# Graph-attention kernel: GpSimd pauses ahead of every fifth gather, destinations spread from two bf16 digits, target rows picked by fp32 products

**Profiler page.** One profiled execution on the slowest core, in us unless ns is written; L12 is line 12 of the kernel. 1 busy time (PEld: TensorE's weight loads), 2 busy tenths in 40 slices (PEclk: granted clock), 3 DMA queues, 4 the chain that ended last, 5 costly groups with the idle time before them and its releaser, 6 DMA issues.

```text
span 8055.9 us, 124611 instructions
## 1 busy us (share of the span) xinstructions
PE 5230.2 (65%) x35216; PEld 4391.4 (55%) x35216; DVE 4818.7 (60%) x13239; ACT 4456.0 (55%) x10887; POOL 4949.0 (61%) x4933
## 2 busy tenths in 40 slices
PE   5776777767777766666666656666656666566656
PEld 3666666666666545555555545535545555455544
DVE  4555555555555656666666666665666666666666
ACT  3555555555555455555656555545565655565646
POOL 4666666666666456666666666646666666666640
PEclk7777777777677656656666666655676666666666
DMA  4323333233333232222222222232222222222221
GB/s 126 86 79 85 86 86 86 79 84 86 85 87 85 76 84 56 57 56 56 56 55 57 57 54 55 56 93 56 56 57 57 56 56 56 57 56 56 56 53 48
DMA packets 454122, 549.90 MB, mean 68 GB/s; under 512 B 196815, under 2 KB 358549, under 8 KB 446135
## 3 DMA queue, kind: packets, MB, share of 16 engines
q0 software_dynamic: 154752, 327.15, 16.3%
q1 hardware_dynamic: 299319, 222.17, 9.9%
HBM read 491.36 MB, written 57.50 MB: 68 GB/s over the span
## 4 chain that ended last, share of the span: by engine, by line
DMA 35%; POOL 33%; issue 24%; PE 4%; DVE 2%; ACT 1%; POOLq 1%; SPq 0%; DVEq 0%; ACTq 0%
DMA xl_g<-xl_tab,idx 34%; POOL xl_g L654 33%; PE PS L687 2%; PE PS L819 1%; PE PS L686 1%; DVE ea L1089 0%; PE PS L749 0%; PE PS L682 0%; POOLq L649 0%; DMA state<-n_new 0%; POOLq L652 0%; ACT n_hT L855 0%; ACT msg L977 0%; DMA ea<-state 0%; DVE ea L1101 0%
## 5 line engine op out<-in xcount | busy, mean ns | idle before, releaser
L654 POOL DMA_INDIRECT xl_g<-xl_tab,idx x4836 | 4812.7, 995 | 2563.3 <-DMA xl_g<-xl_tab,idx 1308.5
L749 PE MATMUL PS<-msg,S 128*128 128x137 f32 x9672 | 1939.0, 373 | 1176.6 <-DVE msg L1249 1176.4
L749 PEld LDWEIGHTS PS<-msg,S 128*128 128x128 f32 x9672 | 1766.5, 268 | 1308.3 <-issue 1197.4
L1156 DVE TENSOR_TENSOR z<-PS,xl_g 128x528 f32<-128x528 f32 x1302 | 866.9, 666 | 2622.6 <-DMA xl_g<-xl_tab,idx 2610.5
L902 ACT ACTIVATE distT<-PS,neg_p 128x512 f32<-128x512 f32 x1302 | 842.2, 647 | 1751.3 <-PE PS L704 1745.7
L716 PE MATMUL PS<-xr_w,ST 128*128 128x132 bf16 x14508 | 1502.5, 274 | 66.5 <-DVE z L1156 51.4
L877 ACT ACTIVATE dist<-node_row,neg_dst 128x128 f32<-128x128 f32 x4836 | 1534.2, 386 | 0.0
L716 PEld LDWEIGHTS PS<-xr_w,ST 128*128 128x128 bf16 x14508 | 1315.8, 126 | 158.2 <-issue 82.9
L704 PE MATMUL PS<-rel,sel 26*128 26x128 bf16 x4836 | 616.6, 259 | 819.7 <-ACT distT L902 736.3
L704 PEld LDWEIGHTS PS<-rel,sel 26*128 26x128 bf16 x4836 | 334.6, 108 | 1077.7 <-ACT distT L902 843.7
L1163 DVE SCALAR_TENSOR_TENSOR am<-z,att_relu 128x512 f32<-128x512 f32 x1302 | 860.7, 661 | 6.5
(11 more groups left out here) (202 smaller groups left out, 4058.7 us busy)
## 6 DMA issues: line engine op xcount, KB each, us to landing
xl_g<-xl_tab,idx POOLq DMA_INDIRECT x4836, 2.5
ea<-edge_attr SPq DMA_DIRECT2D x62, 1248.0 KB, 6.1
xr_w<-xr_tab SPq DMA_DIRECT2D x186, 99.0 KB
xr_tab<-S SPq DMA_DIRECT2D x30, 495.0 KB, 3.6
dst_r<-dst SPq DMA_DIRECT2D x744, 13.0 KB
node_row<-node_id SPq DMA_DIRECT2D x186, 64.0 KB
xl_tab<-xl_g SPq DMA_DIRECT2D x30, 330.0 KB, 3.6
st_old<-state SPq DMA_DIRECT2D x124, 68.0 KB
```

The source lines that it names most:

```text
L654: pool.indirect_dma_start(xl_g[:, q, t, :], None, xl_tab[:, :], bass.IndirectOffsetOnAxis(idx[:, q, t:t + 1], 0))\
L749: last = pe.matmul(agg_ps, S[:, q, t, :], msg[:, t, :], start=t == 0, stop=t == TILES - 1)
L1156: dve.tensor_tensor(out=z[:, (q + g) % 2, 0:n, :], in0=zp[(q + g) % 2][:, 0:n, :], in1=xl_g[:, q, a:a + n, :], op=ALU.add).then_inc(z_done ...
```

**Old kernel.**

| what | value |
|---|---|
| median of 3 runs | 8059.02 us (8056.25 to 8082.51) |
| the profiled execution | 8057.72 us, span 8055.9 us |
| busy: PE, DVE, ACT, POOL | 65%, 60%, 55%, 61% of the span |
| mean granted TensorE clock | 0.68 of full speed |
| chain that ended last: DMA, POOL, issue, PE | 35%, 33%, 24%, 4% |
| GpSimd, splitting into bf16 parts (L631, L632, L634) | 30 rounds, mean 1485, 1630 and 1444 ns |
| first gather of the span starts | 133.8 us |

**Task.**

```python
def _gatv2(x, Wl, bl, Wr, br, att, bias, src, dst, heads, outc, concat):
    xl = (x @ Wl + bl).reshape(n, heads, outc)
    e_feat = leaky_relu(xl[src] + (x @ Wr + br).reshape(n, heads, outc)[dst], NEG_SLOPE)
    logits = jnp.einsum('ehc,hc->eh', e_feat, att)
    m = segment_max(logits, dst)
    a = jnp.exp(logits - m[dst])
    a = a / segment_sum(a, dst)[dst]
    out = segment_sum(xl[src] * a[:, :, None], dst)
    ...
h = x
for each of 3 layers: h = relu(ln(_gatv2(h, ...)))        # all over 6250 nodes
...
sums = segment_sum(edge_attr, dst)                        # 96 values an edge
```

**Patch.** GpSimd now waits ahead of tiles 5, 10, 15, 20 and 25, until the gathers up to tile 3, 8, 13, 18 and 23 have landed; the gathers are counted in ten sets. The destinations are split once, at the start, into two digits of base 128 (`digit_tab`), loaded per item and spread over the partitions by one bf16 product for each group (7 an item, 512 columns each, in place of 26 of 128 columns). `ST` and `xr_w` are fp32, and one fp32 product a tile stands in place of three bf16 ones (26 an item in place of 78); GpSimd's splitting is gone. The reserve for the descriptors of GpSimd's DMAs is set to 8192.

```diff
+PACE = 5
+PAUSES = range(PACE, TILES, PACE)
+STEPS = sorted({PACE * b - 1 for b in range(1, len(PAUSES) + 1)} | {g[-1] + 1 for g in GROUPS})
+SETS = [range(a, b) for a, b in zip([0] + STEPS[:-1], STEPS)]
+SET_OF = [m for m, tiles in enumerate(SETS) for t in tiles]
+PAUSE_FOR = {t: [m for m, tiles in enumerate(SETS) if max(t - PACE - 1, 0) <= tiles[-1] < t - 1] for t in PAUSES}
...
-        xr_tab = scratch("xr_tab", (N_PAD, PARTS * XW), BF16)
+        xr_tab = scratch("xr_tab", (N_PAD, XW))
+        digit_tab = scratch("digit_tab", (2, N_CHUNKS, CHUNK), BF16)
...
+            sp.dma_start(all_dst, dst.rearrange("c t e -> c (t e)").rearrange("c (h e) -> (c h) e", h=2)).then_inc(dst_in, 16)
...
+                sp.dma_start(digits[:, q, :], digit_tab[:, bass.ds(ch, 1), :].rearrange("w a e -> w (a e)")).then_inc(item_loaded[q], 16)
...
-                rounds(pool, (0,), split(stage))
...
-                        for g, tiles in enumerate(GROUPS):
-                            pool.wait_ge(msg_done[g], pairs * (2 * stage) + 2 * i + (q + 1))
-                            pool.sem_inc(spacer, 1)
-                            if g:
-                                pool.wait_ge(most_gathered[g - 1], (pairs * (2 * stage) + 2 * i + (q + 1)) * (16 * (len(GROUPS[g - 1]) - 1)))
+                        v = pairs * (2 * stage) + 2 * i + (q + 1)
+                        for t in range(TILES):
+                            for m in PAUSE_FOR.get(t, ()):
+                                pool.wait_ge(gathered[m], v * (16 * len(SETS[m])))
                                 pool.sem_inc(spacer, 1)
...
+                            if t % 4 == 0:
+                                pool.wait_ge(msg_done[t // 4], v)
+                                pool.sem_inc(spacer, 1)
+                            pool.indirect_dma_start(xl_g[:, q, t, :], None, xl_tab[:, :],
+                                                    bass.IndirectOffsetOnAxis(idx[:, q, t:t + 1], 0))\
+                                .then_inc(last_gathered[q] if SET_OF[t] == len(SETS) - 1 else gathered[SET_OF[t]], 16)
...
-                        for n, t in enumerate(GROUPS[g]):
-                            last = pe.matmul(spread_ps[:, n * P:(n + 1) * P], sel[:, t, :], rel[:, q, :], start=True, stop=True)
-                        last.then_inc(spread, 1)
+                        a, n = GROUPS[g][0] * P, len(GROUPS[g]) * P
+                        pe.matmul(spread_ps[:, 0:n], digit_w[:, :], digits[:, q, a:a + n], start=True, stop=True).then_inc(spread, 1)
...
-                            for w in range(PARTS):
-                                last = pe.matmul(zp[(q + g) % 2][:, n, :], ST[:, t, :], xr_w[:, q, w, :], start=w == 0, stop=w == PARTS - 1)
+                            last = pe.matmul(zp[(q + g) % 2][:, n, :], ST[:, t, :], xr_w[:, q, :], start=True, stop=True)
...
-                        act.copy(n_xr[q][:, :, 0, :], n_lr[q][:, :, 1, :])
...
-                    dve.tensor_scalar(rel[:, q, :], dst_r[0:TILES, q, :], node_row[0:TILES, q, 0:1], None, ALU.subtract)
+                    dve.tensor_tensor(out=neg_node[:, q:q + 1], in0=neg_p[:, :], in1=node_row[:, q, 0:1], op=ALU.subtract)
...
-    nc = bacc.Bacc("TRN2", target_bir_lowering=False, num_devices=1)
+    nc = bacc.Bacc("TRN2", target_bir_lowering=False, num_devices=1, dynamic_dma_scratch_size=8192)
```

More of the change, by code:

```diff
@@ L84 @@
 ROW = C_EA + D_EDGE
-ITEM_DMAS = 5 + HEADS
+ITEM_DMAS = 6 + HEADS
+XL_FREE = NB * 5 * XW
+S_FREE = TILES * P
+DIGIT = 128
 SETUP_ROW_STEPS = 8
@@ L157, in gnn_program @@
         node_row = sb("node_row", [P, 2, P])
-        xr_w = sb("xr_w", [P, 2, PARTS, XW], BF16)
+        xr_w = sb("xr_w", [P, 2, XW])
         xl_g = sb("xl_g", [P, 2, TILES, XW])
@@ L162, in gnn_program @@
         st_new = sb("st_new", [P, 2, ROW])
-        rel = sb("rel", [TILES, 2, P], BF16)
-        sel = sb("sel", [TILES, TILES, P], BF16)
+        digits = sb("digits", [2, 2, CHUNK], BF16)
+        digit_w = sb("digit_w", [2, P], BF16)
         neg_p = sb("neg_p", [P, 1])
+        neg_node = sb("neg_node", [P, 2])
         distT = sb("distT", [P, 2, 4 * P])
@@ L169, in gnn_program @@
         S = sb("S", [P, 2, TILES, P])
-        ST = sb("ST", [P, TILES, P], BF16)
+        ST = sb("ST", [P, TILES, P])
         z = sb("z", [P, 2, 4, XW])
@@ L216, in gnn_program @@
         n_lr = [xl_flat[:, q * NB * 2 * XW:(q + 1) * NB * 2 * XW].rearrange("p (j s f) -> p j s f", j=NB, s=2) for q in range(2)]
-        n_rest = blocks(xl_flat, 2 * NB * 2 * XW, XW)
-        n_xr = [s_flat[:, :].bitcast(BF16)[:, q * NB * PARTS * XW:(q + 1) * NB * PARTS * XW].rearrange("p (j s f) -> p j s f", j=NB, s=PARTS)
-                for q in range(2)]
         n_new = sb("n_new", [P, 2, NB, ROW])
@@ L249, in gnn_program @@
         b_cut = s_flat[0:PARTS, F + 2 * b_all:F + 4 * b_all].bitcast(BF16)
+        all_dst = xl_flat[0:2 * N_CHUNKS, XL_FREE:XL_FREE + CHUNK // 2].bitcast(I32)
+        all_digit = msg_flat[0:2 * N_CHUNKS, 0:CHUNK // 2].bitcast(I32)
+        all_digits = [s_flat[0:2 * N_CHUNKS, S_FREE + w * (CHUNK // 4):S_FREE + (w + 1) * (CHUNK // 4)].bitcast(BF16) for w in range(2)]
         bn = sb("bn", [P, 8, 2])
@@ L274, in gnn_program @@
         lohi_in = sem("lohi_in")
+        dst_in = sem("dst_in")
+        digits_made = sem("digits_made")
+        digits_out = sem("digits_out")
         tab_bc = sem("tab_bc")
@@ L286, in gnn_program @@
         state_stored = sem("state_stored")
-        most_gathered = sems("most_gathered", NG - 1)
-        gathered = [sems(f"gathered{q}_", NG) for q in range(2)]
+        gathered = sems("gathered", len(SETS) - 1)
+        last_gathered = sems("last_gathered", 2)
         spacer = sem("spacer")
@@ L335, in gnn_program @@
         n_made = sem("n_made")
-        split_step = sem("split_step")
         fx_loaded = sems("fx_loaded", 2)
@@ L367, in gnn_program @@
         CONST_DMAS = LAYERS + 2 * LAYERS + 8
-        LN_STEPS, LOGIT_STEPS, H_STEPS, X1_STEPS, O_STEPS, SPLIT_STEPS = 5, 4, 4, 3, 2, 3
+        LN_STEPS, LOGIT_STEPS, H_STEPS, X1_STEPS, O_STEPS = 5, 4, 4, 3, 2
         stored_value = 16 * NODE_STORES
@@ L473, in _ @@
             sp.wait_ge(table_in, 16)
+            sp.wait_ge(digits_made, 4)
+            for w in range(2):
+                sp.dma_start(digit_tab[w].rearrange("c (h e) -> (c h) e", h=2), all_digits[w]).then_inc(digits_out, 16)
+            sp.wait_ge(digits_out, 32)
             pairs = sp.value_load(pairs_i[0:1, 1:2], min_val=MIN_PAIRS, max_val=MAX_PAIRS)
@@ L505, in step @@
                         sp.dma_start(rounds_of(xl_tab, r), n_lr[q][:, :, 0, :]).then_inc(n_stored[q], 16)
-                        sp.wait_ge(split_step, (r + stage * ROUNDS) * SPLIT_STEPS + SPLIT_STEPS)
-                        sp.dma_start(rounds_of(xr_tab, r), n_xr[q].rearrange("p j s f -> p j (s f)")).then_inc(n_stored[q], 16)
+                        sp.dma_start(rounds_of(xr_tab, r), n_lr[q][:, :, 1, :]).then_inc(n_stored[q], 16)
+                        sp.wait_ge(n_first, r + (1 + stage * ROUNDS))
                         sp.dma_start(rounds_of(state, r)[:, :, 0:width], n_new[:, q, :, 0:width]).then_inc(n_stored[q], 16)
@@ L533, in load_window @@
             def load_window(base, q):
-                sp.dma_start(xr_w[:, q, :, :].rearrange("p s f -> p (s f)"), xr_tab[bass.ds(base, P), :]).then_inc(item_loaded[q], 16)
+                sp.dma_start(xr_w[:, q, :], xr_tab[bass.ds(base, P), :]).then_inc(item_loaded[q], 16)
             def load_attributes(k, q):
@@ L901, in onehotT @@
                             act.wait_ge(onehotT_done, done - 2)
-                        act.activation(distT[:, (q + g) % 2, 0:n], spread_ps[:, 0:n], ACT.Abs, bias=neg_p[:, 0:1]).then_inc(spread_read, 1)
+                        act.activation(distT[:, (q + g) % 2, 0:n], spread_ps[:, 0:n], ACT.Abs, bias=neg_node[:, q:q + 1]).then_inc(spread_read, 1)
                         act.wait_ge(spread_read, done)
@@ L1039, in _ @@
             dve.memset(open_max[:, :, :], -BIG)
-            dve.memset(msg[:, :, M_ONE:M_MAX], 1.0).then_inc(table_made, 1)
+            dve.tensor_scalar(digit_w[:, :], k_col[0:2, 0:1].to_broadcast([2, P]), 1.0 - DIGIT, float(DIGIT), ALU.mult, ALU.add).then_inc(table_made, 1)
             dve.wait_ge(table_made, 1)
@@ L1043, in _ @@
             last_pair = dve.value_load(pairs_i[0:1, 2:3], min_val=MIN_PAIRS - 1, max_val=MAX_PAIRS - 1)
+            dve.wait_ge(dst_in, 16)
+            dve.tensor_scalar(all_digit, all_dst, DIGIT.bit_length() - 1, None, ALU.arith_shift_right).then_inc(digits_made, 1)
+            dve.tensor_scalar(all_dst, all_dst, DIGIT - 1, None, ALU.bitwise_and).then_inc(digits_made, 1)
+            dve.wait_ge(digits_made, 2)
+            dve.tensor_copy(all_digits[0], all_digit).then_inc(digits_made, 1)
+            dve.tensor_copy(all_digits[1], all_dst).then_inc(digits_made, 1)
+            dve.wait_ge(digits_made, 3)
+            dve.memset(msg[:, :, M_ONE:M_MAX], 1.0)
```

(9 more changed lines are left out.)

**Effect.** Change in run time: -2.1%.

The changed kernel takes 7893.6 us (median of 8 runs, 7891.2 to 7904.4) against 8064.6 us for the kernel before beside it. The ratio is 0.9785, 95% interval 0.9775 to 0.9796, or 165 to 181 us less.

A forecast was written before the change was run, and what follows sets the result against it. The prediction took GpSimd's stream of gathers, with its pauses, to bound the kernel. Its terms summed as 8059 - 149 (pauses) - 10 (layer 1) - 14 (splitting) + 8 (digits), about 7894 us, range 7820 to 7990.

The forecast's parts named there:

- The main cause: GpSimd's gather stream: it sets the pace, 4836 gathers at 995 ns each, and loses time at its pauses.
- 10 more in layer 1: GpSimd's waits in the first layer: 1.74 us each from slow landings, which the next pause may find; only 10 us counted.
- a pause costs 0.80 us: GpSimd's gathers: one behind a pause comes 1.10 us after the one before, without a pause 0.30 us.
- five pauses cost one less than six: GpSimd's gathers: five pauses an item in place of six, slack kept, remove 186 x 0.80 = 149 us.
- the split's removal: Tail of each node stage: GpSimd's splitting, three operations of about 1.5 us in three stages, goes away, 14 us.
- The start: Before the first layer: cutting the destinations into digits costs perhaps 8 us.
- The products: TensorE, off the path: fp32 product 401 ns a tile against 311 ns for three bf16 ones, 2.3 us more an item.
- the spreading: TensorE: the shorter spreading gives back about the 2.3 us an item that the fp32 products add.
- The rival: Halved descriptor reserve stalls runs of five gathers: two stalls an item add 298 us, about 8190 us; chance of slower 0.08.

**Why the prediction was right, and which of its terms were wrong.**

**The main cause was named rightly.** The forecast was that GpSimd's stream of gathers sets the pace, that a pause costs it time in which no gather is issued, and that one pause fewer in each of 186 items makes the kernel faster, about 7894 us. It took 7893.6 us. The gain is in that stream: 158 us of it by the trace, from the first gather of a layer to its last. It comes with the new pauses and the loop that sets them. In a later round, in which the kernel before took 8143.8 us, the kernel took 7941.4 us with these as the only change; 7947.5 us with the digits, the fp32 products and the missing split besides (and the wait for the stored digits moved a little); and 8140.3 us with six pauses put back and all the rest of the change kept.

**The size came out by terms that cancel, and by luck.** Here a pause's cost is its idle time beyond the usual 0.30 us. The pauses were put at 186 x 0.80 = 149 us and 10 more in layer 1. By the trace the three streams of gathers got 106 + 32 + 20 = 158 us shorter, so the sum of 159 held and its parts did not. Idle time at the pauses fell by 107 us in layer 1 and by 5 in layer 2, and rose by 9 in layer 3, 102 us less in all. Another 61 us are stalls of the kernel before, behind no pause, for which the forecast had no term; the gathers' durations took 4 us back.

- In layers 2 and 3 the term was 62 x 0.80 = 50 us each; 32 and 20 were measured, and the pauses gave none of it to speak of: six of them stood for 271 and 262 us, five for 266 and 271. The step that failed is "a pause costs 0.80 us", read from one row, and with it "five pauses cost one less than six". The pause ahead of tile 24 cost only 0.27 us (idle time 0.57 us on average in layer 2), because the gather ahead of it is often stretched: where it took over 1.2 us (115 of 185 items, 1.68 us on average) the pause was 0.35 us idle, and where it did not (70 items) 1.00 us. The five that are left cost more: the pause ahead of tile 15 takes 1.39 and 1.43 us. What made these two streams shorter is that gathers of tiles 13 and 25, behind no pause, had stood for 1.14 to 1.19 us every 64 to 66 gathers and no longer do (22 and 21 us), and that gathers were shorter (6 and 9 us).
- In layer 1 the term was 60 us, since slow landings were expected to be met by the next pause. 106 were measured: 107 less at the pauses and 19 of stalls, with 20 more for longer gathers. One pause of each item meets the load of 1248 KB of edge attributes and lasted 4.05 us; in the new one more gathers are issued between the load and the pause (3.5 in place of 1.9, on average), and it lasts 3.17 us. That is 0.88 x 62 = 55 us, and the other pauses, four in place of five, are 52 us. With the attribute loads cut to one tile in both kernels, that pause was 1.23 and 1.19 us, and the change took 72 us off layer 1.
- In the node stages, the split's removal was put at 14 us in three stages, 4.6 each. Between the layers 4.6 and 4.2 us were measured. At the start it can't be told apart from the next point.
- The start was put at 8 us for cutting the digits. The first gather came 20.9 us later; this term was mis-sized. VectorE's cutting is the small part; the store of the digits takes 12.1 us to land, and the loads of x wait for it. The chain that ended last, at the start of the changed kernel (start us, duration us, what):

```profile
30.02 12.13 DMA digit_tab<-S
43.55 2.97 DMA ea<-x
46.56 1.34 PE PS L689 x5
```

   Issuing those loads before it had landed brought TensorE's first transposes forward by 4.1 us only, as the load then took 10.7 us in place of 3.0.
- The products were off the path, as said, and their price was right: 1921.7 us over 4836 tiles are 397 ns a tile, against 401 forecast. But the spreading gave nothing back: 613.0 us busy after 616.6, at mean granted clocks of 0.72 and 0.68. The forecast took it to shrink by about 2.3 us an item. Nothing hung on it.
- The rival, that the halved reserve makes a run of five gathers stall, did not happen: the gathers between two pauses follow each other with 0.30 us, without even the stalls that the kernel before had, and the one gather in layer 1 that grew (tile 10, to 1.29 us) grew as much with the full reserve (1.28 us).

The Trainium skill, on the page DMA: Bandwidth & Descriptors, section Queues, rings and completion order, says that each DMA engine serves the queues that have work for it in turn, a packet at a time. By that rule a gather that is issued behind a large load shares the engines with it; the trace agrees, as the pause behind the attribute load was 4.05 us and 1.23 us with that load cut to one tile. The Trainium skill, on the same page, in Anatomy of one DMA, puts the part of a DMA that does not scale with its size at about 2.0 us; the gathers of 66 KB here land 2.5 us after their start. But the landing is not what a usual pause costs here: two undisturbed gathers take 2 x 1.24 = 2.5 us as well, so the awaited one lands about when the next would start. The cost comes behind it: from GpSimd's semaphore instruction behind the wait to the start of the next gather the trace has 0.77 us, at every pause of the kernel before (medians by tile, 0.77 to 0.78).

**What stays open.** What the stalls of 1.14 to 1.19 us are, and what in the rewritten loop ended them: they stood in both profiles of the old loop and in none of the six of the new one, with six pauses or with five, with the default reserve for descriptors or the smaller one. Whether fewer pauses would have helped layers 2 and 3 without that loop was not tried. The profiles show 144 us less and the medians 171, since the one is 20 us above its median and the other 7 below. In the later round, with 8143.8 us for the kernel before in place of 8064.6, the gain was larger, 202 us for the new pauses and 196 us for the changed kernel with only the wait for the digits moved; pauses were longer there (1.16 to 1.25 us idle in place of 1.10), but the kernel before was not profiled in it unaltered. Why the pause ahead of tile 15 is longer than the others in layers 2 and 3 was not tried; most of an item's own loads are issued behind the gathers of tiles 9 to 13.

**What to carry to other kernels.**

Where a stream of small DMAs with a wait every few of them sets the pace, count the waits and price each one where it stands, averaged over many items: one was worth 0.27 us and another 3.75 here, and the one that is typical, 0.80, gave the right sum only by luck. In two of three layers five waits took as long as six. Look also at the idle time where no wait stands: 61 us were there. Look for the large transfer that a wait meets: putting the wait later behind it, so that more is issued meanwhile, was worth 55 us, as much as leaving a wait out in that layer (52 us). And a change that bundles a pace with other products should be taken apart early, with the loop kept as it was: here the products, the digits and the missing split together were worth nothing, but the runs with the old and the new pauses share a rewritten loop that did something of its own.

**What the runs showed of the hardware.**

- **Gathers are stretched while VectorE multiplies.** Of the changed kernel's gathers that took over 1.2 us, 241 of 322 overlap VectorE's message products (fp32, both inputs in SBUF, 0.64 us each, often two in a row); of those below 0.96 us, 403 of 4042 do. In its timeline:

```profile
1510.41 1.27 DVE L1262 TENSOR_TENSOR msg<-xl_g,msg 128x512 f32<-128x512 f32 x2
1510.83 1.68 POOL L661 DMA_INDIRECT xl_g<-xl_tab,idx  x1 [0.31 <-issue]
```

  It is an association; no run took the products away. All stretching together is about 250 us of issue time in either kernel (4816.6 and 4812.7 us busy, less 4836 x 0.944), a larger sum than the change moved.

- **A wait costs by what follows it, and only when it is not met in advance.** In all eight profiles the next gather starts 0.77 to 0.79 us after GpSimd's semaphore instruction behind the wait for a gather (medians by tile, layers 2 and 3, counted from the last of that gather's own waits). Ahead of tiles 4, 8, 12, 16 and 24 of the changed kernel GpSimd waits for messages that were made long before, and the idle time is the usual 0.30 us. Two waits in a row behind a landing add 0.10 us. No run tried a wait for gathers with more slack.

- **One product of 512 columns costs about as much as four of 128.** Seven products an item, six of 512 columns and the last of 256, took 613.0 us of TensorE's time, 471 ns each; 26 of 128 columns took 616.6 us. The mean granted clocks of the two profiles are 0.72 and 0.68.

- **The granted TensorE clock went with the products, not with the pace.** Its rows hold two levels, 1.2 and 2.4 GHz; the mean over the span of the profiled execution is 0.68, 0.679 and 0.687 of 2.4 GHz in the three kernels with three bf16 parts, and 0.714 to 0.722 in the five with one fp32 product, whether they have six pauses or five. The fp32 message sums, unchanged in themselves, took 1939.0 us before and 1792.9 after. None of it reached the time: with the new pauses in both, the kernel with bf16 parts took 7941.4 us and the one with fp32 products 7947.5 us.
